# Placing the counted loops of a graph kernel on boundaries of 256 instructions

**Trace summary.** One profiled execution on the slowest core, in us unless ns is written; L12 is line 12 of the kernel. 1 busy time (PEld: TensorE's weight loads), 2 busy tenths in 40 slices (PEclk: granted clock), 3 DMA queues, 4 the chain that ended last, 5 costly groups with the idle time before them and its releaser, 6 DMA issues.

```text
span 4080.0 us, 70463 instructions
## 1 busy us (share of the span) xinstructions
PE 3350.7 (82%) x18552; PEld 2822.0 (69%) x18553; DVE 2596.1 (64%) x3877; ACT 1015.1 (25%) x1570; POOL 2393.7 (59%) x2363
## 2 busy tenths in 40 slices
PE   6899999999999993899677777878756777777765
PEld 2799999999999993787455655656645555555553
DVE  3699999999999997777566664333343444444433
ACT  2455555555555553344000000000010000000000
POOL 0455555555555550000777767777777777777775
PEclk9899999999999996999998989999979999999997
DMA  3566666666666660465455447545533333333333
GB/s 105 169 187 183 184 183 184 181 182 182 182 179 180 179 177 19 140 209 208 146 159 150 147 146 162 162 147 161 156 101 101 99 94 93 94 98 100 99 100 109
DMA packets 325571, 595.29 MB, mean 146 GB/s; under 512 B 76984, under 2 KB 196136, under 8 KB 325416
## 3 DMA queue, kind: packets, MB, share of 16 engines
q0 software_dynamic: 137984, 411.19, 35.8%
q1 hardware_dynamic: 187432, 182.29, 13.5%
HBM read 477.86 MB, written 115.41 MB: 145 GB/s over the span
## 4 chain that ended last, share of the span: by engine, by line
PE 65%; DVE 11%; issue 10%; POOL 7%; DVEq 3%; DMA 3%; ACT 1%; SPq 0%; POOLq 0%; ACTq 0%
PE pa L599 25%; PE pc L590 14%; POOL fa L397 7%; PE pg L565 4%; PE pu L572 4%; PE pu L576 4%; PE pg L675 4%; PE pu L675 4%; DVE onehot L850 2%; PE pc L585 2%; DMA fa<-proj,gslot 2%; DVE tops L996 2%; DVE key L999 2%; PE pc L675 1%; DVEq L243 1%
## 5 line engine op out<-in xcount | busy, mean ns | idle before, releaser
L397 POOL DMA_INDIRECT fa<-proj,gslot x1568 | 1573.1, 1003 | 950.1 <-DVE gslot L1044 494.6
L599 PE MATMUL pa<-fa,onehot 128*128 128x258 f32 x4776 | 1218.8, 405 | 569.8 <-DVE onehot L850 252.3
L599 PEld LDWEIGHTS pa<-fa,onehot 128*128 128x128 f32 x4776 | 914.7, 198 | 863.2 <-issue 492.6
L379 POOL DMA_INDIRECT fa<-ptab,slot x784 | 816.1, 1041 | 695.8 <-issue 306.2
L590 PEld LDWEIGHTS pc<-ws,hr 128*128 128x128 f32 x4704 | 619.2, 189 | 18.0
L590 PE MATMUL pc<-ws,hr 128*128 128x256 f32 x4704 | 628.2, 282 | 0.0
L882 DVE TENSOR_TENSOR acc<-acc,pa 128x258 f32 x392 | 165.7, 423 | 563.0 <-PE pa L599 561.1
L850 DVE SCALAR_TENSOR_TENSOR onehot<-iota,base,src_f 128x512 f32<-128x512 f32 x377 | 268.4, 749 | 77.7 <-issue 76.1
L446 ACT CAST hr<-fa 128x1024 fp32r<-128x1024 f32 x196 | 206.2, 1052 | 333.9 <-DVE fa L856 333.9
L873 DVE TENSOR_TENSOR acc<-acc,pa 128x258 f32 x205 | 86.9, 424 | 318.0 <-PE pa L599 318.0
L856 DVE TENSOR_TENSOR fa<-fa,pc 128x1024 f32<-128x1024 f32 x196 | 239.4, 1221 | 67.1 <-PE pc L590 66.5
(11 more groups left out here) (129 smaller groups left out, 3580.4 us busy)
## 6 DMA issues: line engine op xcount, KB each, us to landing
proj<-fa SPq DMA_DIRECT2D x400, 256.0 KB, 2.2
fa<-in_ea_t SPq DMA_DIRECT2D x392, 128.0 KB
fa<-proj,gslot POOLq DMA_INDIRECT x1568, 2.8
fa<-ptab,slot POOLq DMA_INDIRECT x784, 3.6
fa<-in_Wrel SPq DMA_DIRECT2D x32, 256.0 KB, 3.0
ptab<-fa SPq DMA_DIRECT2D x25, 256.0 KB, 2.0
res<-in_x SPq DMA_DIRECT2D x1, 3072.0 KB, 15.0
out<-res SPq DMA_DIRECT2D x4, 768.0 KB
```

The source lines that it names most:

```text
L379: pool.indirect_dma_start(pbuf[:, n % 2, j, :], None, ptab[:, :], bass.IndirectOffsetOnAxis(ap=slot[:, n, j:j + 1], axis=0)).then_inc(s_ga ...
L397: pool.indirect_dma_start(gbuf[:, n, j, 0:H], None, proj[k - 1][:, :], bass.IndirectOffsetOnAxis(ap=gslot[:, n, j:j + 1], axis=0)).then_in ...
L599: last = nc.tensor.matmul(pa[:, bank, 0:width], keys[:, at, j, :], rows[:, j, :], start=(n == 0), stop=(n == len(todo) - 1))
```

**Starting point.**

| what | before |
|---|---|
| time, median of 3 runs | 4084.49 us |
| profiled execution, its time / its span | 4082.12 / 4080.0 us |
| mean granted TensorE clock | 0.957 |
| instructions in the profile | 70463 |
| PE (TensorE matmul) busy | 3350.7 us, 82% |
| DVE (VectorE) busy | 2596.1 us, 64% |
| POOL (GpSimd) busy | 2393.7 us, 59% |
| ACT (ScalarE) busy | 1015.1 us, 25% |
| chain of waits that ended last | PE 65%, DVE 11%, issue 10%, POOL 7%, DVEq 3%, DMA 3% |

**Reference program.**

```python
h = relu(layernorm(x))
ei = concatenate([h[src], edge_attr_64])
msg = sigmoid(ei @ Wg + bg) * (relu(ei @ W1 + b1) @ W2 + b2)
x = x + layernorm(segment_sum(msg, dst) + h) * gamma + beta
h = relu(layernorm(x))
# forward: along src -> dst; backward: along dst -> src; each a mean over the node's edges
m_f = segment_mean(einsum(h, Wf)[etype, src] + forward_bias, dst)
m_b = segment_mean(einsum(h, Wb)[etype, dst] + backward_bias, src)
x = x + 2 * (h @ loop_weight) + self_bias + m_f + m_b
```

**Modification.** Eight places that open a counted loop now go through a helper, which asks for an address that is a multiple of 256 instructions just ahead of the loop; the gap is filled with filler instructions. `quads` serves GpSimd (three times) and TensorE (once), so eleven loops are meant. The loops of SyncE, the loops of the relations on TensorE, that of the backward relations on VectorE, and the inner loops of run-time length stay as they were.

```diff
+        def loop(eng, first, end):
+
+            eng.addr_align(256)
+            return eng.Fori(first, end)
...
@@ quads(eng)
-            with eng.Fori(1, ST // GS) as i:
+            with loop(eng, 1, ST // GS) as i:
                 for n in range(GS):
                     yield GS * i + n, n, i
@@ scalar
-            with act.Fori(1, ST // GS - 1) as r:
+            with loop(act, 1, ST // GS - 1) as r:
                 l0_quad(r)
...
-            with act.Fori(1, NQ // 4) as i:
+            with loop(act, 1, NQ // 4) as i:
                 relations(i, True, every=True)
-            with act.Fori(NQ // 4, NQ // 2 - 1) as i:
+            with loop(act, NQ // 4, NQ // 2 - 1) as i:
                 relations(i, True)
@@ tensor
-            with pe.Fori(2, ST // 2) as i:
+            with loop(pe, 2, ST // 2) as i:
                 l0_pair(i)
@@ vector
-            with dve.Fori(2, ST // 2 - 1) as i:
+            with loop(dve, 2, ST // 2 - 1) as i:
                 l0_pair(i)
...
-            with dve.Fori(1, NQ // 4) as i:
+            with loop(dve, 1, NQ // 4) as i:
                 forward_relations(i)
...
-                    with dve.Fori(1, ST // GS) as i:
+                    with loop(dve, 1, ST // GS) as i:
                         w = windows_of(dve, 1, GS * i - 1, GS + 1)
```

**After the run.** Run time stayed within half a per cent, up by 0.43%.

The changed kernel took 4099.86 us (median, 4094.76 to 4108.64) against 4082.55 us of the kernel before on the same chips: a ratio of 1.0043, 95% interval 1.0031 to 1.0056, so it is slower by some 17 us. The profiled execution of the changed kernel lies 5.7 us above its median (4105.56 us, span 4103.7 us), so the two traces differ by 23.7 us, somewhat more than the medians do.

A forecast was written before the change was run, and what follows sets the result against it. TensorE was taken to bound the first stage, and TensorE and VectorE waiting for each other the last. 4084.5 us plus about 8 us of filler less 4 us given back made 4088 us, between 4068 and 4108.

The forecast's parts named there:

- the jumps back would give little: VectorE's jump back in the last stage: taking all 0.24 us of issue from some 48 trips would give 12 us; little expected.
- The other argument: The two queues carrying instructions moved 66 and 89 packets, fewer than the long loops' trips together, so no reload every trip.
- TensorE bounds the first layer: First stage, 120 to 1555 us: TensorE is busy 1417.16 of 1435.00 us, so loop ends can return at most 18 us.
- The price of one slot: Filler at loop entries: 45 ns per slot, taken from a register step; a mean filler of 128 slots costs 5.8 us.
- The sum of 8 us at three entries: Three stage entries: about 8 us of filler remain, since engines pass theirs at the same time and some are ahead.
- The 4 us of gains: The jumps and the shifted code of the relation stage may give back 4 us.
- The way to a slower kernel: All three entries: filler executed in full on the path, near 190 slots each, 26 us, 4110 us; slower by over 0.2%: 0.32.
- the engines pass their filler at the same time: Eleven loops get filler, but engines pass theirs simultaneously and some are ahead of the path, leaving about 8 us in all.

**Why the prediction was right.**

It forecast 4088 us, between 4068 and 4108 us, with no measurable change as the likeliest case, since the loops' jumps back cost little and the filler some microseconds. The time of 4099.86 us lies in the range, but not in the likeliest case (within 0.2%, given a chance of 0.47): the kernel is 0.43% slower, which was given 0.32. That the range holds the time owes much to its width of 40 us; the forecast change was 4 us, and 17 us were measured.

**The main cause.** The filler in front of the loops is executed, slot by slot, and at two loop entries the engine that sets the pace runs through it while everybody waits. At the entry of the first layer's loop TensorE works through 120 slots in 8.7 us and VectorE, at the same time, through 225 in 10.9 us. At the entry of the backward sums TensorE works through 186 slots in 13.4 us and stands idle for 13.30 us. With all loops on the same boundaries but the filler jumped over, the kernel took 4082.54 us against 4088.03 us of the kernel before, and the loss was gone; with the 186 slots alone in the kernel before, aligned to nothing, TensorE stood idle for 13.43 us and the kernel was slower by 0.18% (0.05 to 0.30%).

**That the jumps back would give little: right.** It was argued from 0.24 us between two register steps in the chain of waits. After the change the gap is 0.22 us, and the kernel with placement and without filler has a ratio of 0.9991 (0.9982 to 1.0000) to the kernel before, at most 0.2% faster. The other argument, that the two instruction queues moved 66 and 89 packets, fewer than the long loops together have trips, fits this but is weak: it doesn't exclude a single loop of 48 trips. After the change there were 65 and 102 packets, and as many with the filler jumped over.

**That TensorE bounds the first layer, so that at most 18 us can be gained there: right, and it cuts the other way.** An engine that is busy for 1417 of 1435 us has little slack in which to hide filler; of its 8.7 us, 7.76 us showed as idle time.

**The price of one slot: right for VectorE, too low for TensorE.** The prediction put 45 ns on a slot, from a register step of VectorE. Measured from start to start it was 49 ns on VectorE and 42 ns on GpSimd, but 72 to 73 ns on TensorE, the engine on the path.

**The sum of 8 us at three entries: the step that failed.** It took a mean filler of 128 slots, 5.8 us, for each of three stage entries, let more than half of the 17 us be hidden, so that 8 us remained, and took back 4 us for gains. Two entries are exposed, not three (at the entry of the relations VectorE's 181 slots left TensorE's products without a gap), but each nearly in full: the first layer's costs 7.76 us of idle TensorE and 2.6 us of products at the lower clock, and at the backward sums TensorE stands idle for 13.30 us and the stage gets 11.0 us longer. That is some 20 us in the traces (the first layer's share is 8.6 us if it is taken against the kernel with the filler jumped over), 17 us in the medians. The 4 us of gains are neither shown nor excluded: placed and without executed filler, the kernel is faster by 0.09% (0 to 0.18%), 0 to 7 us. The way to a slower kernel that the prediction named, the filler executed in full with the longest of several engines counting at 190 slots, 26 us, was the mechanism that happened, with one entry too many.

**That the engines pass their filler at the same time: right.** With TensorE's filler jumped over and VectorE's 225 slots executed, TensorE still stood idle for 7.95 us, for VectorE; the two fillers are paid once. And 968 of the 1499 slots, on GpSimd, ScalarE and VectorE off the path, cost nothing measurable (ratio 0.9996, 0.9986 to 1.0007).

**Open.** In the changed kernel the setup ends 2.1 us later (116.91 instead of 114.78 us), ahead of any filler. It was so in three more kernels with the first layer's loops placed (116.63 to 117.11 us), but not where only the backward loop has filler (114.84 us), and hardly in one with all loops placed and VectorE's filler executed (115.11 us). So the placement alone doesn't explain it, and its cause wasn't found; the medians of the kernel with the filler jumped over show no loss.

**What to carry to other kernels.**

Padding in an instruction stream is work: count the slots, price them by the distance between starts on that engine, and ask which engine passes them at a moment when the others wait for it. Before aligning a loop, look in the chain of waits for time at its jump back; 0.24 us between two register steps left some 7 us at the most to win here. Where a loop must be placed, jump over the gap (which left one stall of 3.44 us on VectorE here), or put it where the engine waits anyway.

**What the runs showed of the hardware.**

- A filler instruction has a duration of 13 to 18 ns (median) in the trace, but the next one starts only 39 ns (ScalarE), 42 ns (GpSimd), 49 ns (VectorE) or 72 ns (TensorE) after it. The durations would have put the 186 slots at 2.4 us; they took 13.4 us.
- Jumping over the gap is one branch of 38 to 53 ns on three engines and of 316 to 322 ns on TensorE. At the first layer's loop, 3.44 us passed after it on VectorE with nothing executed; on TensorE the branch ran at 159.6 us, while products issued earlier were still running, and the next one followed at 161.73 us without a gap.
- Two idle stretches of 7.76 and 7.95 us were each followed by products at the lower clock (granted clock 0.50; 2.05 us for eight that take 1.11 us otherwise), so that they cost some 2.6 and 2.3 us more than their length.
